# Feed-forward's output bias added by VectorE, and the first convolution's loops split by phase

**Profiler page.** One profiled execution on the slowest core, in us unless ns is written; L12 is line 12 of the kernel. 1 busy time (PEld: TensorE's weight loads), 2 busy tenths in 40 slices (PEclk: granted clock), 3 DMA queues, 4 the chain that ended last, 5 costly groups with the idle time before them and its releaser, 6 DMA issues.

```text
span 2030.2 us, 40022 instructions
## 1 busy us (share of the span) xinstructions
PE 1659.5 (82%) x7053; PEld 1325.2 (65%) x7054; DVE 1195.0 (59%) x4253; ACT 373.5 (18%) x930; POOL 1213.3 (60%) x1280
## 2 busy tenths in 40 slices
PE   1267888888788889987788888888988888889887
PEld 1255666666676667766577677666767777667766
DVE  8566666666666654545655555455555555555556
ACT  5400111011111101110012222122222222222231
POOL 4466777677777777747775555554655656555300
PEclk9889998889989889999899999999999999999977
DMA  8533333333333365538433333232333333333103
GB/s 246 181 86 94 109 110 107 101 106 109 115 108 111 114 227 177 157 92 281 126 108 87 93 90 88 84 89 80 98 93 88 93 96 98 90 95 89 53 1 127
DMA packets 121077, 228.23 MB, mean 112 GB/s; under 512 B 25960, under 2 KB 79912, under 8 KB 120398
## 3 DMA queue, kind: packets, MB, share of 16 engines
q0 software_dynamic: 59808, 163.13, 27.7%
q1 hardware_dynamic: 50312, 54.35, 8.2%
q10 hardware_dynamic: 10918, 10.36, 1.6%
HBM read 201.43 MB, written 26.32 MB: 112 GB/s over the span
## 4 chain that ended last, share of the span: by engine, by line
PE 50%; DVE 17%; issue 15%; DVEq 12%; POOL 2%; ACT 2%; DMA 1%; ACTq 0%
PE ps_agg L780 20%; PE ps_dn L983 9%; PE ps_up L994 7%; DVE S L1283 3%; DVE S_more L1283 2%; PE ps_up L830 2%; DVEq L1381 2%; PE ps_agg L849 2%; POOL ring L484 2%; PE ps_o L1027 2%; PE ps_dn L981 2%; PE ps_o L930 1%; DVEq L1340 1%; DVEq L1283 1%; PE ps_h L939 1%
## 5 line engine op out<-in xcount | busy, mean ns | idle before, releaser
L484 POOL DMA_INDIRECT ring<-conv_rows,idx x612 | 587.9, 961 | 403.2 <-issue 162.0
L780 PE MATMUL ps_agg<-ring,S 128*128 (+1 forms) x2496 | 612.7, 391 | 152.4 <-DVE acc L1291 58.4
L484 POOL DMA_INDIRECT ring<-normed_rows,idx x600 | 579.0, 965 | 234.5 <-issue 175.2
L780 PEld LDWEIGHTS ps_agg<-ring,S 128*128 128x128 f32 x2496 | 476.0, 195 | 253.1 <-issue 190.2
L1291 DVE TENSOR_TENSOR acc<-acc,ps_agg x406 | 170.6, 420 | 431.8 <-PE ps_agg L780 243.9
L1283 DVE TENSOR_SCALAR S<-iota,dstc,wc 128x128 f32<-128x128 int16 x1264 | 355.5, 354 | 76.5 <-issue 76.3
L780 PE MATMUL ps_agg<-ring,S_more 128*128 (+1 forms) x736 | 231.0, 469 | 168.6 <-DVE S_more L1283 165.9
L780 PEld LDWEIGHTS ps_agg<-ring,S_more 128*128 128x128 f32 x736 | 163.7, 231 | 222.3 <-issue 195.4
L983 PE MATMUL ps_dn<-fw2s,hT 128*128 128x256 f32 x848 | 211.3, 403 | 0.0
L994 PE MATMUL ps_up<-xnT,fw1s 128*128 128x256 f32 x800 | 188.0, 389 | 7.6 <-ACT hT L625 7.6
L983 PEld LDWEIGHTS ps_dn<-fw2s,hT 128*128 128x128 f32 x848 | 164.3, 200 | 40.5 <-issue 19.1
(11 more groups left out here) (272 smaller groups left out, 1549.3 us busy)
## 6 DMA issues: line engine op xcount, KB each, us to landing
ring<-conv_rows,idx POOLq DMA_INDIRECT x612
ring<-normed_rows,idx POOLq DMA_INDIRECT x600
blocks<-first_matrix SPq DMA_DIRECT2D x52, 128.0 KB
blocks<-conv_rows SPq DMA_DIRECT2D x52, 128.0 KB
blocks<-normed_rows SPq DMA_DIRECT2D x10, 640.0 KB, 4.8
first_matrix<-xs SPq DMA_DIRECT2D x5, 1280.0 KB, 12.5
conv_rows<-rows SPq DMA_DIRECT2D x49, 128.0 KB
out_rows<-xs SPq DMA_DIRECT2D x3, 1024.0 KB
```

Source lines behind the costliest of these rows:

```text
L484: pool.indirect_dma_start(out=ring[:, slot * TG + t, :], out_offset=None, in_=rows_of, in_offset=bass.IndirectOffsetOnAxis(ap=at, axis=0)) ...
L780: last = nc.tensor.matmul(to, select[:, t, :], moving, start=(t == 0), stop=(t == TG - 1))
```

**Timings so far.**

| what | value |
| --- | --- |
| time, median of 3 runs | 2,019.27 us (2,012.88 to 2,026.74) |
| profiled execution, its own time | 2,032.0 us |
| span of the profile | 2,030.2 us |
| busy: PE, DVE, ACT, POOL | 82%, 59%, 18%, 60% |
| mean granted TensorE clock | 0.933 |
| chain that ended last, by engine | PE 50%, DVE 17%, issue 15%, DVE's sequencer 12% |

**Reference program.**

```python
def _gcn(x, W, b, src, dst, w, n):
    h = x @ W
    agg = jax.ops.segment_sum(w[:, None] * h[src], dst, num_segments=n)
    return agg + b
# graph block, on the layer-normed x; batch is 0 for every node
h = _gcn(f1, W1, b1, src, dst, values, N)
x = _leaky(jnp.concatenate([h, root1], axis=1))
x = _leaky(_gcn(x, W2, b2, src, dst, values, N))
x = _leaky(jnp.concatenate([x, root2], axis=1) @ Wl + bl)
# feed-forward block, on the layer-normed sum; H = 1024
weights = (jnp.einsum('bsd,do->bso', x, wr) + br)[..., 0]
_, idx = jax.lax.top_k(weights, k)
sel = jnp.take_along_axis(x, idx[:, :kk, None], axis=1)
h = jax.nn.gelu(jnp.einsum('bkd,dh->bkh', sel, w1) + b1)
y = (jnp.einsum('bkh,hd->bkd', h, w2) + b2) * w_sel[..., None]
processed = jnp.zeros_like(x).at[batch_idx, sel_idx].set(y)
return processed + x
```

**Change tried.** The bias row is loaded to all 128 partitions, the down product of the loop has no one-row product, and DVE adds the bias as it takes the sum from PSUM: for odd steps in the piece behind q = 1, for even steps in the piece behind q = 2. ACT has no copy of these sums in the loop; in the code behind the loop ACT and the one-row product stay. In the first convolution the rounds are split into loops by phase, so that the tests of the round number inside them go, on PE and DVE; the old form stays for the case in which steps begin late.

```diff
-        fb2r = acc[0:1, 2, :]
+        fb2b, fb2r = acc[:, 2, :], acc[0:1, 2, :]
...
-                pool.dma_start(fb2r[:, part], fb2[part].rearrange("(o n) -> o n", o=1)).then_inc(landed[1][q], 16)
+                pool.dma_start(fb2b[:, part], fb2[part].rearrange("(o n) -> o n", o=1).to_broadcast([P, part.stop - part.start])).then_inc(landed[1][q], 16)
...
@@ ACT, stage_step1 and norm_step1
-                    keep_ffn(s)
...
-                with act.If((s & 1) < 1):
-                    keep_ffn(s)
-                with act.Else():
+                with act.If((s & 1) > 0):
...
@@ PE
                     if l == 0 and q == QG - 1 and matrix_work:
-                        first_nodes(it)
+                        matrix_work(it)
+
+            def step_rounds(l, it0, it1, steps, matrix_work=first_nodes):
+
+                with pe.Fori(it0, it1) as it:
+                    s = within(pe.snap(step), NIT)
+                    edge_round(l, it, steps, s, matrix_work)
+                    pe.reg_mov(step, s + 1)
...
+                    with pe.If(d < B_IT):
+                        early = within(pe.snap(d), B_IT - 1, NIT - NW + 1)
+                        with pe.Fori(1, early) as it:
+                            edge_round(l, it, None, None, build_tiles)
+                        ahead_of_steps()
+                        step_rounds(l, early, B_IT, steps, build_tiles)
+                        step_rounds(l, B_IT, M_IT, steps, dense_chunk)
+                        step_rounds(l, M_IT, NIT, steps, None)
+                    with pe.Else():
+                        late_rounds(l, d, steps, ahead_of_steps)
...
-            def down_part(window, c0, c1):
-
-                if c0 == 0:
+            def down_part(window, c0, c1, bias=True):
+
+                if c0 == 0 and bias:
                     nc.tensor.matmul(ps_dn[:, 0:D], ones[0:1, :], fb2r, start=True, stop=False)
                 for c in range(c0, c1):
-                    last = nc.tensor.matmul(ps_dn[:, 0:D], hT[:, c, window * P:(window + 1) * P], fw2s[:, c, :], start=False, stop=(c == HC - 1))
+                    last = nc.tensor.matmul(ps_dn[:, 0:D], hT[:, c, window * P:(window + 1) * P], fw2s[:, c, :], start=(c == 0 and not bias), stop=(c == HC - 1))
...
             def down(window):
-                down_part(window, 0, HC)
+                down_part(window, 0, HC, False)
...
@@ DVE
-            def matrix_tiles(it, q, adds):
+            def matrix_tiles(it, q, phase):
...
+                if phase in ("hot", "adds"):
+                    for t in pair:
+                        hot_tile(it, t)
+                        if phase == "adds":
+                            add_tile(it, t)
+                elif phase == "last":
+                    for t in pair:
+                        add_tile(it, t)
+                elif phase == "any":
+                    any_tiles(it, q, pair)
+                if phase in ("last", "chunks") and q == 1:
+                    copy_chunk(it)
...
-                    if matrix == "adds" and q == 0:
+                    if matrix == "any" and q == 0:
                         with dve.If(it > B_IT):
                             add_chunk(it, p0 + 2)
+                    if matrix in ("chunks", "end") and q == 0:
+                        add_chunk(it, p0 + 2)
...
+                    with dve.If(d < B_IT):
+                        early = within(dve.snap(d), B_IT - 1, NIT - NW + 1)
+                        with dve.Fori(2, early) as it:
+                            edge_round(l, it, None, "adds")
+                        ahead_of_steps()
+                        step_rounds(l, early, B_IT, steps, "adds")
+                        step_rounds(l, B_IT, B_IT + 1, steps, "last")
+                        step_rounds(l, B_IT + 1, M_IT, steps, "chunks")
+                        step_rounds(l, M_IT, NIT, steps, "end")
+                    with dve.Else():
+                        late_rounds(l, d, steps, ahead_of_steps, "any")
...
                 z_step1(s)
+                with dve.If((s & 1) > 0):
+                    keep_ffn(s)
+
+            def keep_step(s):
+
+                with dve.If((s & 1) < 1):
+                    keep_ffn(s)
+
+            def keep_ffn(s):
+
+                slot = within(dve.snap(s * -1 + (NW - 1 + A0 + SKEW)), NACC - 1)
+                dve.wait_ge(down_done, s + 2)
+                V.tensor_tensor(flat(acc[:, ds(slot, 1), :]), ps_dn[:, 0:D], fb2b, op=ALU.add).then_inc(down_kept, 1)
...
-            rounds(1, (x1_step, norm_step, no_step), NW - 1, last_norm, lambda: dve.wait_ge(x_again, 16 * (len(XCH) + len(PART))))
+            rounds(1, (x1_step, norm_step, keep_step), NW - 1, last_norm, lambda: dve.wait_ge(x_again, 16 * (len(XCH) + len(PART))))
```

More of the change, by code:

```diff
@@ L860, in rare_edges, with edge_round @@
                         nc.tensor.matmul(ps_up[:, 0, :], S_more[:, 0, :], ring[:, SLOTS * TG, :], start=True, stop=True).then_inc(rare_done[l], 1)
-            def edge_round(l, it, steps, s=None, matrix_work=True):
+            def edge_round(l, it, steps, s=None, matrix_work=first_nodes):
                 if l == 1:
@@ L870, in edge_round, with late_rounds @@
                     if l == 0 and q == QG - 1 and matrix_work:
-                        first_nodes(it)
+                        matrix_work(it)
[4 more added lines that the diff above has]
+                    pe.reg_mov(step, s + 1)
+            def late_rounds(l, d, steps, ahead_of_steps):
+                with pe.Fori(1 - l, d) as it:
+                    edge_round(l, it, None)
+                ahead_of_steps()
+                with pe.If(d < NIT):
+                    step_rounds(l, d, NIT, steps)
+                with pe.Else():
+                    rare_edges(l)
             def rounds(l, steps, stop, ahead_of_steps):
@@ L879, in rounds @@
                     with pe.Fori(0, 1) as it:
[L880 to L890, removed]
+                        edge_round(l, it, None, None, None)
+                    with pe.If(d < B_IT):
[6 more added lines that the diff above has]
+                        step_rounds(l, M_IT, NIT, steps, None)
+                    with pe.Else():
+                        late_rounds(l, d, steps, ahead_of_steps)
+                else:
+                    late_rounds(l, d, steps, ahead_of_steps)
                 done = within(pe.snap(step), NIT - 1)
@@ L1358, in add_chunk, with any_tiles @@
                 V.tensor_tensor(first_acc, first_acc, of, op=ALU.add).then_inc(dense_added, 1)
-            def matrix_tiles(it, q, adds):
+            def matrix_tiles(it, q, phase):
                 pair = range(q * BPER // 2, (q + 1) * BPER // 2)
+                if phase in ("hot", "adds"):
[10 more added lines that the diff above has]
+                    copy_chunk(it)
+            def any_tiles(it, q, pair):
                 with dve.If(it < B_IT):
@@ L1366, in matrix_tiles @@
                         hot_tile(now, t)
[L1367 to L1376, removed]
+                        add_tile(now, t)
+                with dve.Else():
+                    with dve.If(it < B_IT + 1):
+                        for t in pair:
+                            add_tile(within(dve.snap(it), B_IT, B_IT), t)
+                    if q == 1:
+                        with dve.If(it < M_IT):
+                            copy_chunk(within(dve.snap(it), M_IT - 1, B_IT))
             def edge_round(l, it, steps, matrix=None):
@@ L1414, in edge_round @@
                     if matrix and q < 2:
-                        matrix_tiles(it, q, matrix == "adds")
+                        matrix_tiles(it, q, matrix)
                     dve.reg_mov(extras, e1)
@@ L1456, in rare_edges, with step_rounds, late_rounds @@
                 dve.wait_ge(rare_added[l], NM * NW + 1)
+            def step_rounds(l, it0, it1, steps, matrix):
+                with dve.Fori(it0, it1) as it:
+                    s = within(dve.snap(step), NIT)
+                    edge_round(l, it, [lambda piece=piece: piece(s) for piece in steps], matrix)
+                    dve.reg_mov(step, s + 1)
+            def late_rounds(l, d, steps, ahead_of_steps, matrix):
+                with dve.Fori(2 - 2 * l, d) as it:
+                    edge_round(l, it, None, matrix)
+                ahead_of_steps()
+                with dve.If(d < NIT):
+                    step_rounds(l, d, NIT, steps, matrix)
+                with dve.Else():
+                    rare_edges(l)
             def rounds(l, steps, stop, last_step, ahead_of_steps):
@@ L1476, in rounds @@
                         edge_round(l, it, None, "hot")
[L1477 to L1487, removed]
+                    with dve.If(d < B_IT):
+                        early = within(dve.snap(d), B_IT - 1, NIT - NW + 1)
+                        with dve.Fori(2, early) as it:
+                            edge_round(l, it, None, "adds")
+                        ahead_of_steps()
+                        step_rounds(l, early, B_IT, steps, "adds")
```

(7 more changed lines are left out.)

**Outcome.** Change in run time: -1.5%.

| what | before | after |
| --- | --- | --- |
| median of the timed runs | 2,020.3 us (2,012.9 to 2,026.7, 4 runs) | 1,988.3 us (1,984.2 to 1,994.5, 4 runs) |
| span of the profiled execution | 2,030.2 us | 1,986.4 us |

The ratio is 0.9852, with a 95% interval of 0.9806 to 0.9898: 32 us, or 1.5%, faster. In a second set of runs on another chip the change stood at 0.9857 (0.9837 to 0.9877).

A forecast was written before the change was run, and what follows sets the result against it. The prediction took PE to bound the second convolution and DVE's sequencer to carry the first's chain; 2,019 - 23 (bias) - 13 (branches) + 2 (cold loops) = 1,985 us, range 1,963 to 2,006.

The forecast's parts named there:

- 23 us for the bias: Second convolution and feed-forward: 26 to 30 us from removing the one-row product, less 5 given back; 21 to 25 us saved.
- 13 - 2 = 11 us for the loops: First convolution: fewer branches on DVE's sequencer save 13 us; five more loop bodies per engine, entered cold, cost 2.
- 0.62 us from the chain of waits: Second convolution: each one-row product takes 0.62 us of PE's chain; 49 removed give 30 us, or 26 by chain share.
- 5 us would be lost: Second convolution: DVE's added bias work makes it start later and delays selection matrices, giving back 5 us.
- in even steps it stands in the gap before the next sum: Second convolution, even steps: DVE's addition, about 0.42 us, fits where DVE waits 4.42 us for PE's next sum.
- 16 us at most: First convolution: three fewer branches in each of 39 rounds; part hides under DVE's work, so 13 us was taken.
- 0.14 us a test: First convolution, DVE: a branch costs some 0.14 us, from gaps of 0.54 us with the extra chunk-phase test and 0.40 without.
- The cold code: Split loops: five more loop bodies per engine are entered cold, costing 2 us.
- The way to the other side: Second convolution: DVE's held queue loses 1 us per step against 0.5 gained, fetch costs 10; about 2,050 us, slower chance 0.04.

**Why the prediction was right.**

The forecast was 1,985 us with a range of 1,963 to 2,006, and 1,988.3 us were measured. The direction held, and so did the two mechanisms: PE is the bound of the second convolution, and tests on VectorE's sequencer cost time in the first. That the sum came so near is in part luck. The forecast was 23 us for the bias and 13 - 2 = 11 us for the loops. Measured, the bias part alone, the whole change but the new loops, brought 31 us, and with the loops on top of it the gain was 29 to 32 us: too little was forecast for the one, and hardly any of the other shows in the whole change.

**The main cause: PE no longer makes the one-row product.** With the product taken away and nothing put in its place the kernel took 1,974 us, 48 less. The bias part alone took 1,991 us, 31 less. That is as much as the whole change gained. In the two profiles the second convolution's 48 steps fell from 957.7 to 931.2 us.

**The product was priced too low.** The forecast took 0.62 us from the chain of waits, for 49 products, 30 us in all. From the transposes to the next block product PE took 4.50 us before and 3.68 after, so one product costs 0.82 us, or 39 us for the 48 that the loop has. The piece on the chain ended where the next product began; it left out 0.1 us between the transposes and the first product and 0.1 us in the run of the full products. What else there is of the 48 us goes with TensorE's clock: in the second convolution it stood at 1.2 GHz instead of 2.4 for 75 us before and for 51 without the product, and in the first, whose code did not change, for 109 and 82 us.

**What VectorE gives back was priced too low as well.** The forecast said that the addition would fall in a gap and that 5 us would be lost, to selection matrices that come later. Between the kernel without product and addition and the one with the addition on VectorE lie 17 us. In their traces 11.4 us are in the second convolution (910.8 and 922.3 us) and 6.6 us in the first, where both have the same code and the clock stood at 1.2 GHz for 82 and 106 us; those are not the addition's. The step that failed is "in even steps it stands in the gap before the next sum". VectorE has that gap, but PE is not idle in it: its second down product writes the same PSUM bank and needs the addition done. In 8 of the 24 even steps it stood, up to 1.92 us, 9.8 us in all, most of the 11.4. With the first product in another bank this wait was gone, the kernel took 1,976 us, and in the same kernel without the new loops the second convolution took 915.6 us. That is 4.7 more than with no addition at all, at the same 51 us of low clock: about the 5 us of the forecast.

**The branches count, but the test was priced wrongly, and the clock takes back what they give.** The forecast gave 16 us at most to three tests fewer in each of 39 rounds, took 13, and set 2 against them for cold code. The new loops alone took 2,009 us, 13 less, and with them on VectorE alone 2,008: PE's tests cost nothing that can be measured. The forecast's 0.14 us a test came from two gaps of 0.54 and 0.40 us that it took to differ by a test. The gap of 0.54 us lost its test and fell to 0.34: 0.20 us. The gap of 0.40 us had no test of the round number to lose and fell to 0.27; why stays open. The Trainium skill ("Advanced Engine Details and Errata", section "Control Flow Timing") gives about 108 ns to a compare-and-branch; the measured 0.20 us is nearly twice that, and it decides.

The size agrees by steps 0 to 24. Where TensorE's clock stood at 1.2 GHz for nearly the same time in them, 63 us in three traces with the new loops and 65 in two with the old, they took 363.6 to 363.7 us against 376.6 and 379.6: 13 to 16 us less. But the clock was not the same in all traces. The six with the old loops had 48 to 65 us at 1.2 GHz in these steps and took 370.0 to 379.6 us; the eight with the new loops had 63 to 83 us and took 363.6 to 374.3. The means are 374.3 and 366.7, which leaves 8 us.

**A limit was not seen: GpSimd's pace.** From step 24 to 44 the new loops take 304.4 to 306.4 us with all gathers and the old ones 305.3 to 307.3. Twelve gathers of 1.25 us make 15.0 us a round. With a sixth of the gathers left out the new loops take 292.3 us there, while the old ones stay at 305.9: GpSimd's gathers are a floor right at VectorE's pace, so nearly all that the new loops save is saved in steps 0 to 24.

**The cold code.** The last rounds, steps 44 to 48, took 32.9 us in every kernel with the old loops and 35.5 to 39.5 us in every kernel with the new ones. In the change most of the 2.8 us stand at one place, behind the last of the new loops, where VectorE's program passes over the old form of the loops. These are the last addition of the rounds before and after:

```profile
891.70 0.42 DVE L1291 TENSOR_TENSOR acc<-acc,ps_agg  x1 [0.66 <-PE ps_agg L780]
```

```profile
873.55 0.42 DVE L1307 TENSOR_TENSOR acc<-acc,ps_agg  x1 [2.88 <-issue]
```

So VectorE stood 2.2 us longer and waited for nothing that the profile shows. The 2 us set aside for new loops were of that order; whether it is instruction fetch was not tried.

**The parts do not add up.** Alone they give 31 and 13 us, together 29 to 32. The traces put it down to TensorE's clock. Without the new loops the mean granted clock was 0.938 to 0.949 with the bias part alone, in six executions, and with them 0.930 to 0.937, in eight; with the spare bank it was 0.941 to 0.945 and 0.935 to 0.939. With the whole change the time at 1.2 GHz in the second convolution was 65 us, with the bias part alone 44. Four small copies put ahead of that convolution, 2 us of added work, brought it to 43 us and the 48 steps from 931.2 to 922.3 us, the very time of the bias part alone, and only those steps changed in which the time at the low clock changed. So 9 of the missing 15 us are seen in the traces as the clock's. That the timed runs hold the same share is likely, not shown. Why the clock stands lower with the new loops stays open.

**The way to the other side did not come.** The forecast's slow case wanted each step to lose 1 us to VectorE's held queue and 10 us of instruction fetch. The waits exist but total 9.8 us.

**What to carry to other kernels.**

Price an instruction on the bound engine by the distance between its neighbours with and without it, not by its own piece on the chain: 0.82 us against 0.62 here. When work moves from the bound engine to one with idle time, ask who waits for its result; here a spare PSUM bank turned a gain of 29 us into 47. When an engine is made faster, look at the next one's own pace before counting the gain: VectorE's branches and GpSimd's gathers lay within 2 us of each other over 20 steps.

**What was not expected of the hardware.**

The granted clock stands at only two levels in every record here, 1.2 and 2.4 GHz. Four small copies put ahead of a stretch moved it by 9 us of 931, with 22 us less at the lower level; over the 14 traces a microsecond at the lower level cost 0.3 to 0.7 us, by an estimate from stretches with the same code. Runs of one kernel on one chip show it too: the bias part alone took 2,001.5 us at a mean granted clock of 0.938 and 1,981.2 us at 0.949. The Trainium skill ("TensorE: Matmul & The Clock Gate", section "What's actually happening") says that there are only these two states, 4 of 8 and 8 of 8 pulses, that the lower one is the default, and that activity releases it; the traces agree on the two levels. A difference of 10 us between two builds of this kernel can be the clock's, so parts of a change should be judged by stretches between marks as well as by the end.
